# Message stage joins rows three groups ahead and transposes behind the product; first stage counts four keys to a root and norms half its rows between scans

## The edit

In the first stage `EARLY_ROWS = 13` splits the norm: 13 chunks get their statistics and 12 their norm before the scans, the others one at a time at every second round of the scans. ACT does four compares of key 0 ahead of each of the first 13 roots; the other 12 roots stand ahead of every second compare of key 1. PE sums key 0 after chunk 14 and key 1 after all chunks. In the message stage DVE joins three groups before the loop and then group g + 3, and PE does product(g) ahead of turn(g + 2).

```diff
             statistics(0)
-            for c in range(1, NCH):
+            for c in range(1, EARLY_ROWS):
                 statistics(c)
                 norm(c - 1)
...
-            norm(NCH - 1)
...
             for v in range(HB + 1):
+                c = EARLY_ROWS + v // 2
+                if v % 2 == 0 and c <= NCH:
+                    if c < NCH:
+                        statistics(c)
+                    norm(c - 1)
                 if v + 1 < HB:
                     select(v + 1)
...
-            compare(0, 0)
-            for c in range(NCH):
+            beside = (HB + EARLY_ROWS - 1) // EARLY_ROWS
+            for c in range(EARLY_ROWS):
+                for v in range(c * beside, min((c + 1) * beside, HB)):
+                    compare(0, v)
                 root(c)
-                for v in (2 * c + 1, 2 * c + 2):
-                    if v < HB:
-                        compare(0, v)
             act.wait_ge(split[1], 3)
             for v in range(HB):
+                if v % 2 == 0 and EARLY_ROWS + v // 2 < NCH:
+                    root(EARLY_ROWS + v // 2)
                 compare(1, v)
...
                 mm.then_inc(turned, 1)
-            pe.wait_ge(loaded, 3 * 16)
-            pe.wait_ge(consts, 5)
-            for s in S:
-                pe.wait_ge(counted[s], 1)
...
+                if c == EARLY_ROWS + 1:
+                    pe.wait_ge(loaded, 3 * 16)
+                    pe.wait_ge(consts, 5)
+                    total(0)
+            total(1)
...
             for g in range(NG):
-                if g + 2 < NG:
-                    turn(g + 2)
                 pe.wait_ge(y_kept, g + 1)
                 after(pe, z_kept, g - 2)
                 product(w1, m_ps[g % 3], y[g % 3], width[g], z_made)
+                if g + 2 < NG:
+                    turn(g + 2)
...
-            join(0)
-            join(1)
+            for g in range(3):
+                join(g)
             dve.wait_ge(rooted, 1)
             nc.vector.reciprocal(norm[:, :], root[:, :]).then_inc(inverted, 1)
             for g in range(NG):
-                if g + 2 < NG:
-                    join(g + 2)
+                if g + 3 < NG:
+                    join(g + 3)
                 dve.wait_ge(z_kept, g + 1)
                 statistics(g, statted1)
```

More of the change, by code:

```diff
@@ L531, in _, with total @@
             pe.wait_ge(ident_in, 16)
+            def total(s):
+                pe.wait_ge(counted[s], 1)
+                nc.tensor.matmul(sums[s][:, 0:HB], upper_t[:, :], count[s][:, :], start=True, stop=True)
+                if s == 0:
+                    nc.tensor.matmul(sums[s][:, 128:129], upper_t[:, :], ones[:, 0:1], start=True, stop=True)
+                nc.tensor.matmul(sums[s][:, 64:64 + HB], ones[:, :], count[s][:, :], start=True, stop=True).then_inc(summed[s], 1)
             for c in range(NCH):
@@ L1377 @@
 GR = 5
+EARLY_ROWS = 13
 def bucket_rows(nc, sp, order, rec, bucket, loaded):
```

## What the kernel has to compute

```python
xn = _layernorm(x, axis=-1)                      # first stage: 25 chunks of 250 rows
x = x + _L0_gnn_ref(xn, src, dst, edge_weight, ...) + _L0_mix_ref(xn[None], ...)[0]
# inside _L0_gnn_ref, message stage: the sum over edges, (1 + eps) x added, @ w1,
# batch norm over all nodes, relu, @ w2, times the degree norm, batch norm again
```

## Where the time went without the edit

| | us |
|---|---|
| median of three runs | 6194.62 |
| lowest, highest | 6185.03, 6197.06 |
| profiled execution, own time | 6188.35 |
| its span, first to last instruction | 6186.2 |
| first stage | 0 to 273 |
| message stage | 3321 to 3527 |

### Its profile

The page is one execution under the profiler, slowest core; times in us unless marked ns, Lnnn a source line. Parts: engine busy times, 40 slices in busy tenths (PEclk is TensorE's granted clock), DMA queues, the critical chain, the costliest instruction groups (busy, mean ns, idle before and its releaser), DMA issues. The chain is left out here.

```text
span 6186.2 us, 86702 instructions
## 1 busy us (share of the span) xinstructions
PE 5214.3 (84%) x25560; PEld 4402.6 (71%) x25560; DVE 3419.9 (55%) x8881; ACT 2912.3 (47%) x7017; POOL 3387.9 (55%) x3345
## 2 busy tenths in 40 slices
PE   2187997799887999788997799999688888887799
PEld 1176886688776888677886588888456666675588
DVE  7875666523385333683332455555567777776641
ACT  6053444345465555564553333333255555554444
POOL 0177777774466565565644377750317777777100
PEclk9998999999998999998998799999789999998899
DMA  3022212223344333443342312221324444445401
GB/s 110 18 63 59 50 45 60 67 73 89 91 136 121 95 95 89 119 127 104 98 82 72 114 46 58 60 53 43 87 67 113 109 113 109 113 112 97 95 30 34
DMA packets 398606, 512.91 MB, mean 83 GB/s; under 512 B 98183, under 2 KB 336061, under 8 KB 395709
## 3 DMA queue, kind: packets, MB, share of 16 engines
q0 software_dynamic: 135008, 236.92, 16.1%
q1 hardware_dynamic: 263133, 270.47, 15.0%
HBM read 405.08 MB, written 102.04 MB: 82 GB/s over the span
## 5 line engine op out<-in xcount | busy, mean ns | idle before, releaser
L276 POOL DMA_INDIRECT edges_g<-xn_rows,edges_idx x880 | 858.6, 976 | 572.7 <-issue 237.8
L1445 POOL DMA_INDIRECT messages_g<-h_rows,messages_idx x880 | 916.3, 1041 | 435.0 <-issue 264.1
L237 POOL DMA_INDIRECT sorted_dst<-edges_record,edges_place x784 | 810.0, 1033 | 529.2 <-POOLq L87 260.2
L237 POOL DMA_INDIRECT sorted_src<-edges_record,edges_place x784 | 778.6, 993 | 567.0 <-issue 230.9
L1007 PE MATMUL forward_f_ps<-forward_out,forward_w 128*128 128x250 f32 x3200 | 735.1, 376 | 4.6 <-issue 4.6
L1017 PE MATMUL forward_y_ps<-forward_w,forward_g 128*125 128x256 f32 x3200 | 722.7, 379 | 0.0
L1007 PEld LDWEIGHTS forward_f_ps<-forward_out,forward_w 128*128 128x128 f32 x3200 | 610.3, 191 | 80.8 <-issue 6.0
L1017 PEld LDWEIGHTS forward_y_ps<-forward_w,forward_g 128*125 128x125 f32 x3200 | 592.4, 188 | 84.8
L1614 PE MATMUL forward_s_ps<-messages_g,messages_one 128*128 128x257 f32 x1760 | 473.5, 415 | 126.6 <-DVE messages_one L1525 121.4
L1036 ACT ACTIVATE forward_g<-forward_f_ps,forward_b 128x250 f32<-128x250 f32 x800 | 331.1, 465 | 450.9 <-PE forward_f_ps L1007 449.7
L1614 PEld LDWEIGHTS forward_s_ps<-messages_g,messages_one 128*128 128x128 f32 x1760 | 340.4, 203 | 205.9 <-DVE messages_one L1525 153.2
(11 more groups left out here) (459 smaller groups left out, 10882.5 us busy)
## 6 DMA issues: line engine op xcount, KB each, us to landing
mix_rows<-forward_y SPq DMA_DIRECT2D x125, 250.0 KB
qT<-attend_qT SPq DMA_DIRECT2D x100, 250.0 KB, 3.0
forward_q<-qT SPq DMA_DIRECT2D x100, 250.0 KB
attend_x<-mix_rows SPq DMA_DIRECT2D x75, 250.0 KB
forward_xin<-mix_rows SPq DMA_DIRECT2D x75, 250.0 KB
edges_g<-xn_rows,edges_idx POOLq DMA_INDIRECT x880, 3.7
messages_g<-h_rows,messages_idx POOLq DMA_INDIRECT x880, 3.1
sorted_dst<-edges_record,edges_place POOLq DMA_INDIRECT x784
```

The source lines that it names most:

```text
L237: self.nc.gpsimd.indirect_dma_start(self.orders[s][0], bass.IndirectOffsetOnAxis(self.place[s][:, j:j + 1], 0), self.record[s][:, j, :], N ...
L276: self.nc.gpsimd.indirect_dma_start(self.g[n % GR][:, j, 0:D], None, self.table_d, bass.IndirectOffsetOnAxis(self.idx[:, t:t + 1], 0)).the ...
L1445: self.nc.gpsimd.indirect_dma_start(self.g[n % GR][:, j, :], None, self.table_d, bass.IndirectOffsetOnAxis(self.idx[:, t:t + 1], 0)).then_inc(
```

## Expected

Loads bound the norms, DVE the scans, and a ring of waits between engines the message stage. Savings of 12 + 76.6 = 88.6 us, from a median of 6194.62, gave 6106 us, range 6092 to 6128.

## Measured

The kernel now needs 1.2% less time.

The changed kernel takes 6111.4 us, the median of four runs (6104.0 to 6113.4). Runs of the kernel before in the same comparison have a median of 6189.8 us. The ratio is 0.9875, with a 95% interval from 0.9858 to 0.9892: 78 us less (67 to 88), where 88.6 less and a median of 6106 us were forecast. The profiled execution took 6113.4 us, its span is 6111.4 us.

A forecast was written before the change was run, and what follows sets the result against it.

The forecast's parts named there:

- The first stage: Norms and scans: scans start 35.8 us earlier but grow by 24.0, net 12 us less, bounds 2 and 14.
- The blank table's stall of ACT: Norms ahead of the scans: chunk 8, behind the blank table, comes late and costs ACT 1.3 us.
- The six copies: Between DVE's last early norm and the scans: six record copies of at most 0.68 us, 4.1 us together.
- 24.0: Scans: growth in us from the moved work, 12 chunks of 1.92 us and one norm of 0.96.
- The ring: Message loop: join, transpose, product, copy and statistics wait on each other; the edits open it, leaving PE's list the longest.
- 2.3 us a group: Message loop: PE's time per group at full clock, 1.8 us for the product and 0.50 for the turn.
- The low clock, the first rival: Message loop: PE's clock stays at 1.2 GHz, 4.5 us a group, stage 33 us less, kernel 6149; chance 0.09.
- The stall behind the norm: Message loop: the degree norm's 11.4 us load delays load 8, stalling PE about 2 us (0, or 8.2).
- POOL ends last: Message stage: POOL's columns outlast compute's end at 3443, so the stage ends at 3449.2, 76.6 us less.
- The 1.5 us that I added: Message stage: POOL's columns slowed by contention with DVE's denser joins, 1.5 us more, bounds 0 and 6.
- The slower rival: Message stage: POOL waits every four columns for scattered rows to land; at 5 us a wait, kernel 6226; chance 0.02.
- Loads as the pace, the third: Message loop: each load takes 8.2 us, 3.1 us a group, 77 us less in all, kernel 6118; chance 0.06.

The follow-up runs named there:

- the first set: Each stage's edit alone, and each message half alone, against the kernel before: message 0.9890, first stage 0.9985, TensorE's order 0.9898, join 0.9887.
- one number: POOL's scatter columns in the message stage cut from 96 to 80, against the changed kernel: 6104.9 us, beside 6115.8.

## Looking back

### Why the prediction was right, and where it was off

The forecast of 6106 us was 5 us under the measured median, with the mechanisms as foretold in both stages but for the message stage's end. Part of that closeness is luck: the first stage gave 3.5 us more than forecast and the message stage some 7.5 less (69 against 76.6), and 6106 was counted from a median 5 us above that of the kernel before in the comparison. As a saving, 88.6 us were forecast and 78 measured, just outside its interval. The terms:

- **The first stage: 12 less forecast, 15.5 measured** (mean end of the stage 272.1 in five profiles with the old one, 256.6 in eight with the new at 13 chunks). The order of events was right; three sizes were off, all to one side. The blank table's stall of ACT did not show, and DVE was done with the last early norm at 64.25 instead of 66.2. The six copies took 3.5 us instead of 4.1. And the scans with their chunks, 72.15 to 244.19, take 172.0 us against 150.7 before: 21.3 more, not 24.0, since a chunk between two scans is 1.82 us and overlaps their ends. That is outside my bounds of 2 and 14, as are the 17.9 of the profiled pair.
- **The ring: right that it opens,** but the working takes the two edits as one. Each opens it alone, as the first set shows. The rows could have told it, for a round at the high level of the clock: from the statistics at 3341.26 to the copy's end at 3345.72 the links add up to 4.5 us, and over two rounds that is 2.2 a group, PE's own list.
- **2.3 us a group: 2.16 measured.** A turn between two products costs 0.27 us of pitch, not the 0.50 between its start and the product's in the earlier trace rows. The low clock, the first rival, did not come: 1.00 in the loop.
- **The stall behind the norm: about 2 us forecast for PE, 2.31 measured** (DVE waited for 4.43); 5.68 and 6.03 of DVE in two other executions.
- **POOL ends last: right. That the stage ends with its last column, at 3449.2, is the step that failed.** Counted from the stage's start I had 128.5 us, the trace has 133.8. POOL's 96 columns took 124.0 us instead of 127.8: its waits on its own transfers add up to 2.6 us as before, and its longer columns (six, over the others' 0.96) cost 1.8 us where eleven cost 3.2. The 1.5 us that I added for joins at more than twice the pace are not borne out, but their sign is not shown either: with one or both message edits the 96 columns took 124.0 to 127.7 us in five profiles, with the old one 126.3 and 127.3. But behind them stand 7.9 us of drain and 1.2 us of barrier and load, which my sum left out. Both rows were in the trace of before, where 70 us of compute hid them.
- **Sum.** The spans of the profiled pair differ by 74.8 us: 17.9 + 72.7 less, 10.9 back in the mixer stages and 4.9 behind the message stage, in work that the change does not touch. From several profiles the two stages give 15.5 + 69 (203.8 as the mean of two message stages before, 134.7 of three after) = 85 us; the medians give 78, with an interval of 67 to 88.

The slower rival, columns that wait for rows to land, did not show: no such wait of the changed kernel's 96 columns was over 0.92 us in its first profile, and two of about 2 us stood in its second. Loads as the pace, the third, show in the stall alone.

### What to carry to other kernels

When a stage is shortened until another engine ends it, the end of that engine is not its last useful instruction: read its drain and the barrier behind it in the old trace, where they are hidden, and count them. Then shift work from that engine to a stage that has room; here one number gave 11 us in the medians. A ring over engines is divided by the number of rounds over which it closes, so here the first round of lead brought nearly all, and the next only 4 us.

### What the runs showed of the hardware

- POOL's drain in the message stage ended 6.60 us behind 80 indirect scatters, 7.90 behind 96 and 9.21 behind 112, 0.08 us for each. With the rows of 96 known to have landed it still took 7.9 us. At the end of the stage behind it took 3.0, 1.7 and 0.4 us, also 1.31 us for 16 scatters, but far less than 0.08 us for each of them. What it does in that time was not found.
- One load of 3125 KB ahead of loads that are needed at once held up DVE by 4.4 to 6.0 us. The same bytes in ten pieces between these loads cost 0.4 to 0.6 us in four profiles.
- The same kernel's median differed by 24 us, 0.4%, between three chips (6179 to 6203), as much as the smaller of the two edits brings.
